# A fused image-and-text layer on one core: the first batch's chain rearranged, and the transposes of the loop put behind layer 1

## The chip, the core and the metric

The kernel runs on one core of a Trainium2 chip. The metric is device time of one execution in microseconds, all eight batches and all loads and stores included. Engines as the profile names them: PE (TensorE, with PEld its weight loads), DVE (VectorE), ACT (ScalarE), POOL (GpSimd), SP (SyncE, which issues most DMAs).

## What is computed

Inputs are eight RGB images of 256x256 and eight texts of 77x256. For every batch:

```
h  = concat(edge_map(x), txt)                       # 333 tokens of 256 features, f32
hn = layernorm(layernorm(h)) * ln_g + ln_b
m  = depthwise 3-tap mix of hn along the tokens (zero padding) + mix_b
u, xs, dec, sel, g = tanh/tanh/sigmoid/sigmoid/sigmoid of (m @ W + b)
states: s = dec * s + (1 - dec) * xs, along the tokens (64 features)
y  = (sel * states) @ Wso + bso
h1 = h + layernorm(h) + (g * y + (1 - g) * u) @ Wout + bout
out = h1 + three sign-weight layers (256 -> 1024 -> 1024 -> 256, relu between) of layernorm(h1)
```

The edge map is a grey image (three colours weighted), two 3x3 Scharr convolutions, their absolute values added and halved. k0, k1 and k2 are boolean matrices that stand for weights of +1 and -1.

## The kernel before, in words

Tokens are cut into tiles of 128, 128 and 77 rows (t = 0, 1, 2); the 256 features are two halves (f, or k where they are contracted). The order of work on every engine is written out by hand, one instruction stream per engine, tied by semaphores (`wait(engine, signal, batch, k)`).

Steady state: `step(b)` runs batch b's three sign-weight layers on PE (`layer1`, `layer2`, `layer3`, f16 pairs of a high and a low part, L1032 and L1033 in `both`, L1076), threads batch n = b+1's mixer between them, and prepares the tokens of batch t = b+2 on DVE and ACT. `layer1` and `layer2` have four parts q; each part's result leaves PSUM twice: ACT writes the high part (`h0_high`, `h1_high`, L481), DVE the low part (`h0_low`, `h1_low`, L794). In batch n's mixer the normalized tokens are transposed into PSUM tensor A (`transposes`, L953), between parts 2 and 3 of layer 1; ACT copies A twice (`to_feature_major` into hT, L448, with gain and bias; `middle_tap` into mid, L452), and DVE makes `mixT` from these with two instructions a half (`mix_before` L709, `mix_after` L714). Then come the matmuls `state_inputs`, `u_inputs`, `g_inputs` behind layer 2 part 0, the scan (`scan_states`), `state_output` (L1016), the blend on DVE (`blend`), `mixer_output` (L1025), `residual`, the second norm's statistics, the reciprocal root on POOL (`rsqrt2`, L392), ACT's `normalize2` (L442), and a second transpose on PE in the midst of layer 3. The edge map of batch t is 16 DVE instructions (`edges`, L611).

The first batches have no cover, so a prologue runs them in another form. PE is kept busy with throwaway matmuls (`keep_busy`, L975), then does batch 0's edge map as matmuls with band matrices (`conv_rows`, L978) and a correction for the rows at the seam of the two image halves (`conv_seam`, L981, three rows deep). The bands are made by ACT (`band_middle`, L529) and DVE (`band_outer`, L619 and L622) from the taps. DVE makes the grey image (`gray_green` L591, `gray_blue` L595) between these. Behind it come tokens (L628), statistics (L635), `rsqrt1` on POOL (L388), `normalize_first` (L686), the transposes, the mix, the mixer, the residual (L761), statistics (L767), `rsqrt2`, `normalize2_first` (L779), transposes, `x2_high`/`x2_low` (L477, L788), and then layer 1 of batch 0. The weights k0, k1, k2 (uint8) are turned into f16 between these: `w0_half` on DVE (L783), `w1_convert` on ACT (L525), w2 on POOL (L396). Batch 1's edge map and first norm are done in the prologue too (its `normalize(1, 1)`, L436, its res, L693).

## Time and profile before

| | us |
|---|---|
| median of 3 timed runs | 353.53 (353.45 to 356.59) |
| profiled execution, its own time | 354.74 |
| its span, first to last instruction | 352.9 |

The profiled execution took 1.84 us more than its span; that part lies outside the instructions. A line of the timeline gives the start, the time, engine, line, operation, output and inputs, count, and in brackets how long the engine sat idle before it and what released it. The time of several instructions in one line runs from the first start to the last end. A matmul in f32 counts as two instructions.

### The profile page before, as it was taken

To read this page: it belongs to the slowest core of one execution; us is meant where nothing else is said; L and a number is where in the kernel's file an instruction comes from. 1 tells how busy PE (TensorE), PEld (TensorE's weight loads), DVE (VectorE), ACT (ScalarE), POOL (GpSimd) and SP (SyncE) were. 2 spreads that over 40 slices of the span, in tenths; PEclk is the share of its full clock that TensorE was granted. 3 is DMA by queue.
4 is the path that set the end of the run, shared out by engine and by line. 5 is a ranking of instruction groups with operands and counts; after the bars stand their busy time and mean duration, and the time that the engine had idled before them with its cause. 6 is when DMAs were issued, how large, how long until landed. Compare 5 with 4: busy or idle time off the path is not lost.

```text
span 352.9 us, 6149 instructions
## 1 busy us (share of the span) xinstructions
PE 340.3 (96%) x2222; PEld 241.8 (69%) x2222; DVE 267.9 (76%) x586; ACT 157.2 (45%) x275; POOL 26.3 (7%) x43
## 2 busy tenths in 40 slices
PE   6989779999999999999999999999999999999996
PEld 5755646678766776678666776678667876678665
DVE  3767679996899779996999779996999773445212
ACT  4366856215743286216733385207732455033110
POOL 3040110010000200010000200020000200000000
PEclk9989999999999999999999999999999999999999
DMA  5850003100320014001220014001100010001001
GB/s 192 272 161 9 0 12 98 51 3 1 108 90 3 0 48 147 2 0 39 69 89 0 0 48 150 0 0 48 60 0 0 0 41 0 2 0 41 0 2 39
DMA packets 15731, 16.05 MB, mean 45 GB/s; under 512 B 2453, under 2 KB 13937, under 8 KB 15717
## 3 DMA queue, kind: packets, MB, share of 16 engines
q1 hardware_dynamic: 15264, 15.71, 13.7%
q8 instruction: 9, 0.15, 0.2%
q10 hardware_dynamic: 453, 0.15, 0.2%
q14 instruction: 5, 0.04, 0.0%
HBM read 9.96 MB, written 2.73 MB: 36 GB/s over the span
## 4 chain that ended last, share of the span: by engine, by line
PE 90%; issue 3%; DVE 3%; POOL 1%; DMA 1%; ACT 1%; ACTq 0%; DVEq 0%; POOLq 0%
PE psQ L1032 24%; PE psQ L1033 23%; PE psQ L1076 12%; PE psA L986 6%; PE psB L1025 5%; PE psB L986 5%; PE psB L993 3%; PE psA L953 3%; PE psQ L978 2%; PE psA L1016 2%; PE psB L997 2%; PE psQ L981 1%; DMA taps<-in_row_pack_dram 1%; PE psB L1033 1%; PE psB L1032 1%
## 5 line engine op out<-in xcount | busy, mean ns | idle before, releaser
L1032 PE MATMUL psQ<-r0h,w 128*128 128x333 f16 x512 | 145.9, 304 | 0.2 <-DVE r0l L794 0.2
L1033 PE MATMUL psQ<-r0l,w 128*128 128x333 f16 x512 | 145.8, 304 | 0.0
L1032 PEld LDWEIGHTS psQ<-r0h,w 128*128 128x128 f16 x512 | 49.5, 97 | 27.2 <-issue 3.7
L1033 PEld LDWEIGHTS psQ<-r0l,w 128*128 128x128 f16 x512 | 49.5, 97 | 24.0 <-issue 1.3
L611 DVE SCALAR_TENSOR_TENSOR edge<-gray,taps,edge 128x512 f32<-128x512 f32 x96 | 65.6, 744 | 0.2
L481 ACT ACTIVATE r1h<-psQ 128x666 f16<-128x666 f32 x32 | 23.2, 724 | 69.1 <-PE psQ L1033 69.1
L794 DVE SCALAR_TENSOR_TENSOR r1l<-psQ,r1h 128x666 f16<-128x666 f32 x32 | 27.2, 849 | 33.8 <-ACT r1h L481 33.8
L1076 PE MATMUL psQ<-w,r1h 128*128 128x256 f16 (+1 forms) x192 | 42.8, 273 | 0.0
L1076 PE MATMUL psQ<-w,r1l 128*128 128x256 f16 (+1 forms) x192 | 42.8, 273 | 0.0
L442 ACT ACTIVATE norm<-h,nmr,rs 128x256 f32<-128x256 f32 x21 | 11.1, 591 | 51.7 <-DVE nmr L774 51.7
L388 POOL TENSOR_TENSOR rs<-var,neg_half 128x3 f32<-128x3 f32 x16 | 13.4, 853 | 218.3 <-DVE var L671 218.3
L1032 PE MATMUL psQ<-x2h,w 128*128 128x333 f16 x96 | 27.6, 305 | 1.9 <-DVE r0l L794 1.1
L794 DVE SCALAR_TENSOR_TENSOR r0l<-psQ,r0h 128x666 f16<-128x666 f32 x24 | 20.4, 852 | 10.4 <-ACT r0h L481 10.3
L1033 PE MATMUL psQ<-x2l,w 128*128 128x333 f16 x96 | 27.6, 304 | 0.0
L481 ACT ACTIVATE r0h<-psQ 128x666 f16<-128x666 f32 x24 | 17.3, 727 | 13.8 <-PE psQ L1033 13.8
L1076 PEld LDWEIGHTS psQ<-w,r1h 128*128 128x128 f16 (+1 forms) x192 | 20.0, 104 | 2.3
L1076 PEld LDWEIGHTS psQ<-w,r1l 128*128 128x128 f16 (+1 forms) x192 | 20.0, 104 | 1.7
L986 PE MATMUL psA<-mixT,w_in 128*128 128x333 f32 x64 | 20.1, 456 | 0.0
L986 PE MATMUL psB<-mixT,w_in 128*128 128x333 f32 x64 | 19.5, 444 | 0.0
L1025 PE MATMUL psB<-w_out,zT 128*128 128x256 f32 (+1 forms) x84 | 19.3, 379 | 0.0
L1025 PEld LDWEIGHTS psB<-w_out,zT 128*128 128x128 f32 (+1 forms) x84 | 14.5, 175 | 3.2 <-DVE zT L738 0.2
L986 PEld LDWEIGHTS psB<-mixT,w_in 128*128 128x128 f32 x64 | 12.0, 189 | 6.1 <-issue 0.5
(116 smaller groups left out, 464.3 us busy)
## 6 DMA issues: line engine op xcount, KB each, us to landing
img<-in_x_dram SPq DMA_DIRECT2D x7, 768.0 KB, 4.8
gray<-gray SPq DMA_DIRECT2D x12, 225.8 KB
out_dram<-outb SPq DMA_DIRECT2D x8, 256.0 KB
k_raw<-in_L_ffn_k_dram SPq DMA_DIRECT2D x1, 1024.0 KB, 6.8
img<-in_x_dram SPq DMA_DIRECT2D x3, 256.0 KB, 5.1
w_in<-in_w_pack_dram SPq DMA_DIRECT2D x1, 704.0 KB, 4.2
h<-in_txt_dram SPq DMA_DIRECT2D x8, 77.0 KB
out_dram<-outb SPq DMA_DIRECT2D x8, 77.0 KB
```

What stands on the lines that cost most here:

```text
L388: nc.gpsimd.tensor_tensor(rs1[:, form], var1[:, form], neg_half[:], ALU.pow).then_inc(pow1.sem, 1)
L442: act_fn(norm2[:, t], h1[:, par, t], ACT.Identity, scale=rs2[:, t:t + 1], bias=nmr2[:, t:t + 1]).then_inc(norm2_ok.sem, 1)
L481: act_fn(dst[:, 2 * q:2 * q + 2, 0:S], src[:, :, 0:S], ACT.Relu).then_inc(done.sem, 1)
L611: V.scalar_tensor_tensor(edge[c][:], gray[:, par, dy, :, dx:dx + D], taps[:, tap:tap + 1], edge[c][:], ALU.mult, ALU.add).then_inc(edge_ac ...
L794: V.scalar_tensor_tensor(dst[:, 2 * q:2 * q + 2, 0:S], src[:, :, 0:S], 0.0, high[:, 2 * q:2 * q + 2, 0:S], ALU.max, ALU.subtract).then_inc ...
L953: last = nc.tensor.transpose(A[:, f, t * P:t * P + rows], src[0:rows, t, f * P:(f + 1) * P], ident[0:rows, 0:rows])
L986: last = mm(dst, w[:, k, f * P:(f + 1) * P], mixT[:, k], start=(k == 0), stop=(k == NF - 1))
L993: last = mm(Bk[:, 0, 0:S], w_sd[:, k], mixT[:, k], start=(k == 0), stop=(k == NF - 1))
L1025: last = mm(dst[0:rows, t // 2, (t % 2) * D:(t % 2 + 1) * D], lhs, w_out[:, k], start=(k == 0 and t != 1), stop=(k == NF - 1), skip_group_ ...
L1032: mm(dst, lhs, high[:, k, 0:S], start=first, stop=False)
L1033: return mm(dst, lhs, low[:, k, 0:S], start=False, stop=last)
L1076: last = mm(dst, r1[:, k, t * P:t * P + rows], w2[:, k], start=(k == 0 and part == 0 and t != 1), stop=(k == NH - 1 and part == 1), skip_g ...
```

## The change

- Seams: `seam_w` and `seam` get 128 rows (zeros but for three), POOL clears them.
- Loads: SP takes the taps and colours 0 and 2, ACT colour 1. k0 comes right behind the first seam rows, then k1; w_in (the mixer's weights) moves behind the second seam rows. ACT calls Sigmoid once on a one-column tile before its remaining DMAs.
- Order of the prologue on DVE and ACT: four band pairs before batch 0's grey image; all six middle bands before ACT's `gray_first`.
- Mix: `to_feature_major` and the `hT`, `mid`, `mixa` tensors are gone. ACT writes the middle tap straight into `mixT`; DVE corrects the two end tokens with a two-column add, then adds the two outer taps from PSUM A in place (`mix_taps`, three instructions a half instead of two). This holds for the prologue and for the loop.
- Prologue on PE: `state_and_u_first` starts with the first half of `mixT`; `mixer_output_first` writes three tiles to three PSUM banks; most of batch 1's last edge matmuls move from ahead of the state matmuls to behind `mixer_output_first`; `keep_busy(8)` becomes `keep_busy(4)`.
- Prologue on DVE: `blend_first` gives way to `blend`; residual and statistics alternate tile by tile; `w0_half(0)` moves ahead of batch 0's tokens, `w0_half(1)` behind the mix; batch 1's tokens go ahead of `x2_low`. On ACT `w1_convert` is cut in other places. On POOL the conversion of w2 moves from ahead of `rsqrt2(0)` to behind `rsqrt1(1)`.
- Loop on PE: all four parts of layer 1 run first, then the transposes of batch n. ACT's and DVE's mix instructions for both halves follow `h0_high(b, 3)` and `h0_low(b, 3)`.

```diff
+        FIRST_OUT = (A[:, 0, 0:D], A[:, 1, 0:D], Bk[:, 0, 0:D])
...
-            for c in range(3):
+            sp.dma_start(rows_all[:, 0:18], row_pack[0:18].partition_broadcast(P)).then_inc(ld_taps, 16)
+            for c in (0, 2):
                 sp.dma_start(img[:, 0, c], x[0, c].rearrange("(j p) w -> p j w", p=P)).then_inc(ld_colour[c], 16)
             sp.sem_inc(st_out.sem, st_out.start)
             load_image(1, 1)
             sp.wait_ge(h0_clear, 1)
...
+            sp.wait_ge(seam_clear, 2)
             load_seam(0)
-            sp.dma_start(w_in[:], w_pack.rearrange("(f p) n -> p f n", p=P)).then_inc(ld_win, 16)
+            sp.dma_start(k0_raw[:], k0.rearrange("(f p) n -> p f n", p=P)).then_inc(ld_k[0], 16)
             sp.dma_start(k1_raw[:], k1.rearrange("(f p) n -> p f n", p=P)).then_inc(ld_k[1], 16)
             load_seam(1)
-            sp.wait_ge(gray_clear, 4)
-            sp.dma_start(k0_raw[:], k0.rearrange("(f p) n -> p f n", p=P)).then_inc(ld_k[0], 16)
+            sp.dma_start(w_in[:], w_pack.rearrange("(f p) n -> p f n", p=P)).then_inc(ld_win, 16)
...
+            sp.wait_ge(gray_clear, 4)
...
+            nc.gpsimd.memset(seam[:], 0.0).then_inc(seam_clear, 1)
...
+            rsqrt2(0)
+            rsqrt1(1)
             pool.wait_ge(ld_k[2], 16)
             nc.gpsimd.tensor_scalar(w2[:], k2_raw[:], 2.0, -1.0, ALU.mult, ALU.add).then_inc(w_ready[2], 1)
-            rsqrt2(0)
-            rsqrt1(1)
...
-            def to_feature_major(n, f, done=1):
-
+            def middle_tap(n, f):
                 wait(act, pe_t1, n, f + 1)
-                act_fn(hT[:, f, 1:1 + S], A[:, f, 0:S], ACT.Identity,
-                       scale=col_g[:, f:f + 1], bias=col_b[:, f:f + 1]).then_inc(hT_ok.sem, done)
-
-            def middle_tap(n, f):
-                act_fn(mid[:, f], A[:, f, 0:S], ACT.Identity,
-                       scale=mid_scale[:, f:f + 1], bias=mid_bias[:, f:f + 1]).then_inc(mid_ok.sem, 1)
+                act_fn(mixT[:, f], A[:, f, 0:S], ACT.Identity,
+                       scale=mix_scale[:, f, 1:2], bias=mid_bias[:, f:f + 1]).then_inc(mid_ok.sem, 1)
...
                 h0_high(b, 2)
-                if mixer:
-                    to_feature_major(n, 0)
-                    middle_tap(n, 0)
                 h0_high(b, 3)
                 if mixer:
-                    to_feature_major(n, 1)
-                    middle_tap(n, 1)
+                    for f in range(NF):
+                        middle_tap(n, f)
                 if tokens:
...
+            act.dma_start(img[:, 0, 1], x[0, 1].rearrange("(j p) w -> p j w", p=P)).then_inc(ld_colour[1], 16)
+            act.wait_ge(table_set, 1)
+            act_fn(table_out[:], table_in[:], ACT.Sigmoid)
...
-            band_middle(0, 0)
+            for c in range(2):
+                for dx in range(3):
+                    band_middle(c, dx)
             gray_first(0, 0)
-            band_middle(0, 1)
-            band_middle(0, 2)
-            for dx in range(3):
-                band_middle(1, dx)
             wait(act, gray_sum, 0, 1)
             gray_first(1, 1)
             edge_fold_first(0, 0)
             edge_fold_first(0, 1)
             act.wait_ge(aff_set, 2)
             act.wait_ge(ld_k[1], 16)
-            w1_convert(0, 2)
+            w1_convert(0, 1)
             normalize_text_first()
-            act.wait_ge(ld_col, 16)
-            act.wait_ge(hT_clear, 2)
-            to_feature_major(0, 0, done=NF)
-            act.wait_ge(mid_const, 3)
-            middle_tap(0, 0)
-            act.wait_ge(first_hT, 1)
-            middle_tap(0, 1)
+            act.wait_ge(mid_const, 7)
+            for f in range(NF):
+                middle_tap(0, f)
             edge_fold_first(1, 0)
+            w1_convert(1, 2)
             gate_state(0)
             gate_u(0)
             gate_g(0)
-            w1_convert(2, NH)
+            w1_convert(2, NH - 1)
             normalize2_text_first()
             edge_fold_first(1, 1)
             act.wait_ge(sgn_set, 2)
             x2_high(0)
+            w1_convert(NH - 1, NH)
             normalize(1, 1)
...
+            def mix_taps(n, f):
+
                 wait(dve, mid_ok, n, f + 1)
-                V.scalar_tensor_tensor(mixa[:, f], hT[:, f, 0:S], col_mixw[:, f, 0:1], mid[:, f],
+                ends = mixT[:, f, 0:S:S - 1]
+                V.tensor_tensor(ends, ends, end_shift[:, f], ALU.add).then_inc(mix_a.sem, 1)
+                wait(dve, mix_a, n, 2 * f + 1)
+                V.scalar_tensor_tensor(mixT[:, f, 1:S], A[:, f, 0:S - 1], mix_scale[:, f, 0:1], mixT[:, f, 1:S],
                                        ALU.mult, ALU.add).then_inc(mix_a.sem, 1)
-
-            def mix_after(n, f):
-                wait(dve, mix_a, n, f + 1)
-                V.scalar_tensor_tensor(mixT[:, f], hT[:, f, 2:S + 2], col_mixw[:, f, 2:3], mixa[:, f],
+                wait(dve, mix_a, n, 2 * f + 2)
+                V.scalar_tensor_tensor(mixT[:, f, 0:S - 1], A[:, f, 1:S], mix_scale[:, f, 2:3], mixT[:, f, 0:S - 1],
                                        ALU.mult, ALU.add).then_inc(mix.sem, 1)
...
+            def residual_and_stats_first():
+
+                wait(dve, res_ok, 0, NT)
+                for k, t in enumerate(RESIDUAL_ORDER):
+                    wait(dve, pe_out, 0, k + 1)
+                    rows = P if t < 2 else TXT
+                    V.scalar_tensor_tensor(h1[0:rows, 0, t], FIRST_OUT[t][0:rows], nmr[0:rows, 0, 0, t:t + 1], res[0:rows, t],
+                                           ALU.add, ALU.add).then_inc(h1_ok.sem, 1)
+                    wait(dve, h1_ok, 0, k + 1)
+                    V.bn_stats(st2[:, t], h1[:, 0, t]).then_inc(ln2.sem, 1)
...
-                if mixer:
-                    mix_before(n, 0)
-                    mix_after(n, 0)
                 h0_low(b, 3)
                 if mixer:
-                    mix_before(n, 1)
-                    mix_after(n, 1)
+                    for f in range(NF):
+                        mix_taps(n, f)
                 if tokens:
                     edges(t, par, 0, 2)
                 h1_low(b, 0)
...
-            band_outer(0, 0)
+            for dx in range(3):
+                band_outer(0, dx)
+            band_outer(1, 0)
             dve.wait_ge(ld_colour[1], 16)
             gray_green(0, 0)
             dve.wait_ge(ld_colour[2], 16)
             dve.wait_ge(gray_clear, 2)
             gray_blue(0, 0)
-            band_outer(0, 1)
-            band_outer(0, 2)
-            for dx in range(3):
+            for dx in (1, 2):
                 band_outer(1, dx)
-            gray_green(1, 1)
-            gray_blue(1, 1)
             dve.wait_ge(ld_row, 16)
             V.tensor_scalar(sgn[:], s_in, 0.0, None, ALU.is_ge).then_inc(sgn_set, 1)
+            dve.wait_ge(ld_col, 16)
+            V.tensor_tensor(mix_scale[:], col_g.unsqueeze(2).to_broadcast([P, NF, 3]), col_mixw, ALU.mult).then_inc(mid_const, 1)
+            V.tensor_tensor(mix_shift[:], col_b.unsqueeze(2).to_broadcast([P, NF, 3]), col_mixw, ALU.mult).then_inc(mid_const, 1)
             dve.wait_ge(sgn_set, 1)
             V.tensor_scalar(sgn[:], sgn[:], 2.0, -1.0, ALU.mult, ALU.add).then_inc(sgn_set, 1)
+            dve.wait_ge(mid_const, 2)
...
+            gray_green(1, 1)
+            dve.wait_ge(mid_const, 4)
...
+            gray_blue(1, 1)
+            dve.wait_ge(mid_const, 5)
+            V.tensor_tensor(mid_bias[:], mid_bias[:], col_mixb, ALU.add).then_inc(mid_const, 2)
             V.tensor_tensor(s_mag[:], s_in, sgn[:], ALU.mult).then_inc(mag_set, 1)
-            dve.wait_ge(ld_col, 16)
...
+            norm1_stats_first(0, 2)
...
+            dve.wait_ge(ld_k[0], 16)
+            w0_half(0)
             dve.wait_ge(s_set, 1)
             V.tensor_tensor(s_all[:, 1:2], s_all[:, 0:1], rows_all[:, row_at["s"][0] + 2:row_at["s"][1]], ALU.mult).then_inc(s_set, 1)
-            norm1_stats_first(0, 2)
             for j in range(2):
                 tokens_first(0, j)
                 dve.wait_ge(first_tok, j + 1)
             norm1_bias(0, 0)
             normalize_first(0)
             residual_bias(0, 0)
-            second_half_feature_major()
-            mix_before(0, 0, first=True)
-            mix_after(0, 0)
-            mix_before(0, 1, first=True)
-            mix_after(0, 1)
-            norm1_residual(0)
+            dve.wait_ge(mid_const, 7)
+            for f in range(NF):
+                mix_taps(0, f)
+            w0_half(1)
+            norm1_residual(0, (0,))
             scan_states(0)
-            dve.wait_ge(ld_k[0], 16)
-            w0_half(0)
-            blend_first()
+            norm1_residual(0, (1, 2))
+            blend(0)
             dve.wait_ge(h1_clear, 1)
-            residual(0, 0, out_psum=A)
-            norm2_stats(0, 0)
+            residual_and_stats_first()
             moments_first(0, ln2, st2, mom2)
             norm2_variance(0, 1)
-            w0_half(1)
             norm2_bias(0)
             normalize2_first()
-            x2_low(0)
             for j in range(2):
                 tokens_first(1, j)
+            x2_low(0)
             norm1_stats_first(1, 2)
...
+            def state_and_u_first():
+
+                wait(pe, mix, 0, 1)
+                project_part(Bk[:, 0, 0:S], w_sd, 0, 0)
+                project_part(A[:, 0, 0:S], w_i, 0, 0)
+                wait(pe, mix, 0, 2)
+                project_part(Bk[:, 0, 0:S], w_sd, 0, 1).then_inc(pe_sd.sem, 1)
+                for k in range(NF):
+                    for half, (lo, hi) in enumerate(SEL_TOKENS):
+                        sel_mm = mm(Bk[half * SD:(half + 1) * SD, 1, 0:hi - lo], w_sel[:, k], mixT[:, k, lo:hi],
+                                    start=(k == 0), stop=(k == NF - 1))
+                        if k == NF - 1:
+                            sel_mm.then_inc(pe_sd.sem, 1)
+                project_part(A[:, 0, 0:S], w_i, 0, 1).then_inc(pe_u.sem, 1)
+                project(A[:, 1, 0:S], w_i, 1).then_inc(pe_u.sem, 1)
...
+            def mixer_output_first():
+
+                for k in range(NF):
+                    wait(pe, yz, 0, 3 * (k + 1))
+                    for t in RESIDUAL_ORDER:
+                        if k == 0 and t == 1:
+                            wait(pe, yz, 0, 4)
+                        rows = P if t < 2 else TXT
+                        last = mm(FIRST_OUT[t][0:rows], zT[:, k, t * P:t * P + rows], w_out[:, k],
+                                  start=(k == 0), stop=(k == NF - 1))
+                        if k == NF - 1:
+                            last.then_inc(pe_out.sem, 1)
...
-                for q in range(NPAIR - 1):
+                for q in range(NPAIR):
                     layer1(b, q)
                 if mixer:
                     transposes(norm, norm_ok, n, pe_t1)
-                layer1(b, NPAIR - 1)
                 layer2(b, 0)
...
-            for dx in range(3):
+            for dx in range(2):
                 conv_rows(1, 1, 0, dx)
-            conv_seam(1, 1, 0)
             pe.wait_ge(ld_win, 16)
-            state_inputs(0)
-            u_inputs(0)
+            state_and_u_first()
             g_inputs(0, (0,))
             pe.wait_ge(ld_wout, 48)
             state_output(0)
             g_inputs(0, (1,))
-            mixer_output(0, blended=(4, 6), dst=A)
+            mixer_output_first()
+            conv_rows(1, 1, 0, 2)
+            conv_seam(1, 1, 0)
             for dx in range(3):
                 conv_rows(1, 1, 1, dx)
             conv_seam(1, 1, 1)
-            keep_busy(8)
+            keep_busy(4)
             transposes_first(norm2, first_norm2, norm2_ok, pe_t2)
             keep_busy(2)
             pe.wait_ge(w_ready[0], 2)
```

## Rows read from the trace of the kernel before

**Rows 1.** The page: busy time and share of the span, all engines.
```profile
PE 340.3 (96%) x2222; PEld 241.8 (69%) x2222; DVE 267.9 (76%) x586; ACT 157.2 (45%) x275; POOL 26.3 (7%) x43
```

**Rows 2.** Chain of waits, in order of time: start, time, what.
```profile
279.25 0.66 PE psA L953 x6
...
318.41 0.57 PE psA L953 x6
```

**Rows 3.** Timeline of the loop, DVE, from layer 1 part 2 of one batch.
```profile
130.09 0.85 DVE L794 SCALAR_TENSOR_TENSOR r0l<-psB,r0h 128x666 f16<-128x666 f32 x1 [0.28 <-ACT r0h L481]
...
132.19 0.56 DVE L709 SCALAR_TENSOR_TENSOR mixa<-hT,cols,mid 128x333 f32<-128x333 f32 x1
132.78 0.57 DVE L714 SCALAR_TENSOR_TENSOR mixT<-hT,cols,mixa 128x333 f32<-128x333 f32 x1
133.26 0.85 DVE L794 SCALAR_TENSOR_TENSOR r0l<-psQ,r0h 128x666 f16<-128x666 f32 x1
...
135.10 1.41 DVE L611 SCALAR_TENSOR_TENSOR edge<-gray,taps,edge 128x512 f32<-128x512 f32 x2
```

**Rows 4.** Timeline of the same batch, a small DVE instruction and ACT.
```profile
154.66 0.16 DVE L645 TENSOR_TENSOR dif<-st 128x3 f32<-128x3 f32 x1
...
160.42 1.58 ACT L442 ACTIVATE norm<-h,nmr,rs 128x256 f32<-128x256 f32 x3 [7.65 <-DVE nmr L774]
```

**Rows 5.** Timeline of the prologue, PE.
```profile
1.52 4.67 PE L975 MATMUL psQ<-identw 128*128 128x128 f32 x26 [1.52 <-POOL identw L367]
7.97 2.86 PE L978 MATMUL psQ<-gray,band 128*128 128x256 f32 x12 [1.78 <-DVE gray L595]
...
19.88 0.90 PE L953 MATMUL psA<-identw,norm 128*128 128x128 f32 x6 [0.97 <-DVE norm L686]
20.71 1.13 PE L981 MATMUL psQ<-seam,seam_w 3*128 3x256 f32 x4
21.77 2.93 PE L978 MATMUL psQ<-gray,band 128*128 128x256 f32 x6
...
25.50 1.39 PE L993 MATMUL psB<-mixT,w_in 128*128 128x333 f32 x4
...
43.94 0.32 PE L1032 MATMUL psQ<-x2h,w 128*128 128x333 f16 x1 [0.74 <-DVE x2l L788]
```

**Rows 6.** Timeline of the prologue, DVE.
```profile
7.22 0.69 DVE L595 SCALAR_TENSOR_TENSOR gray<-img,gray_b 128x512 f32<-128x512 f32 x1
7.83 0.34 DVE L619 SCALAR_TENSOR_TENSOR band<-identw,taps,band 128x128 f32<-128x128 f32 x1
...
8.48 0.35 DVE L619 SCALAR_TENSOR_TENSOR band<-identw,taps,band 128x128 f32<-128x128 f32 x1
...
22.10 0.95 DVE L709 SCALAR_TENSOR_TENSOR mixa<-hT,cols,mid 128x333 f32<-128x333 f32 x1 [0.65 <-ACT mid L452]
...
34.40 0.51 DVE L752 TENSOR_TENSOR zT<-gyu,uT 128x333 f32<-128x333 f32 x1
...
37.66 1.07 DVE L767 BATCH_NORM_STATS2 st<-h 128x6 f32<-128x256 f32 x3
...
44.27 0.75 DVE L628 TENSOR_TENSOR h<-edge_abs 128x256 f32<-128x256 f32 x2
...
48.69 1.28 DVE L693 SCALAR_TENSOR_TENSOR res<-h,rs1p,rows_all 128x256 f32<-128x256 f32 x3
```

**Rows 7.** The page: DMA issues, KB each, us to landing.
```profile
w_in<-in_w_pack_dram SPq DMA_DIRECT2D x1, 704.0 KB, 4.2
```

**Rows 8.** Timeline of the prologue, ACT.
```profile
26.93 0.54 ACT L457 ACTIVATE dec<-psB,cols 64x333 f32<-64x333 f32 x1 [2.58 <-PE psB L993]
```

**Rows 9.** Timeline of the prologue, POOL.
```profile
20.80 1.90 POOL L396 TENSOR_SCALAR w<-k_raw 128x2048 f16<-128x2048 uint8 x1 [0.79 <-DMA k_raw<-in_L_ffn_k_dram]
39.36 1.76 POOL L392 TENSOR_TENSOR rs<-var,neg_half 128x3 f32<-128x3 f32 x1 [16.66 <-DVE var L770]
```

**Rows 10.** Windows of the prologue, PE: busy, granted clock, DMA share, GB/s.
```profile
22.00:23.00 1.00, 1.00 (x3) 0.50 0.25 84
```

More of the change, by code:

```diff
@@ L319, in load_seam @@
                     three = bass.AP(row.tensor, row.offset, [list(row.ap[0]), [1, 3], [1, D]])
-                    sp.dma_start(seam[:, n, slot], three).then_inc(seam_rows[n], 16)
+                    sp.dma_start(seam[0:3, n, slot], three).then_inc(seam_rows[n], 16)
             def store(n):
@@ L738, in blend, with residual @@
                     V.tensor_tensor(zT[:, f], gyu[:, f], uT[:, f], ALU.add).then_inc(yz.sem, 1)
[L740 to L754 removed]
+            def residual(n, par):
                 wait(dve, res_ok, n, NT)
@@ L981, in conv_seam, with project_part @@
                 mm(Q[j][:, c, 0:D], seam_w[:, c, j], seam[:, n, j], start=False, stop=True).then_inc(first_conv, 1)
+            def project_part(dst, w, f, k):
+                return mm(dst, w[:, k, f * P:(f + 1) * P], mixT[:, k], start=(k == 0), stop=(k == NF - 1))
             def project(dst, w, f):
@@ L1024, in mixer_output @@
                         lhs = zT[:, k, t * P:t * P + rows]
-                        last = mm(dst[0:rows, t // 2, (t % 2) * D:(t % 2 + 1) * D], lhs, w_out[:, k],
+                        last = mm(Bk[0:rows, t // 2, (t % 2) * D:(t % 2 + 1) * D], lhs, w_out[:, k],
                                   start=(k == 0 and t != 1), stop=(k == NF - 1), skip_group_check=True)
-                        if k == NF - 1 and t > 0:
+                        if k == NF - 1:
                             last.then_inc(pe_out.sem, 1)
```

71 lines of the change are left out of this document (22 added, 49 removed).

## The prediction

> **What bounds the kernel now.** I read the page first: PE is busy for 96% of the span [rows 1]. So the loop should be PE's, and an edit on another engine should cost nothing there. The chain of waits checks that. The second transposes (L953) of two successive batches start at 279.25 and 318.41, 39.16 apart; the first took 0.66 and the last 0.57 [rows 2]. The last belongs to a step in which DVE has no tokens to prepare. The missing 0.09 in the others is PE standing still for the third normalized tile. So the loop has a second bound, 0.09 us behind PE's own 39.07: DVE.
>
> The timeline of DVE shows where that bound comes from. From `h0_low` part 2 at 130.09 on, each DVE instruction begins as the one before ends [rows 3]; it goes on so through edges, scan, blend, statistics and residual, until the root on POOL lets ACT normalize at 160.42 to 162.00 [rows 4]. The third tile is ready just as PE gets to it. The reader is to see that DVE has no slack in that stretch: what is added there moves PE's transposes, and after them the next batch.
>
> The prologue is the other place. Layer 1 starts at 43.94 [rows 5]. Up to there one chain passes through all engines: grey image 7.91 [rows 6], edge matmuls 7.97, first transposes done at 20.78, mix, state matmuls at 25.50 [rows 5], the gates, blend, residual, second norm.
>
> **The change, part by part.** Sums go by the profiled execution, 354.74; the median of the timed runs is 1.21 lower, and I take that off at the end.
>
> *Loop, mix.* Before, a half's mix is two instructions, 0.59 from first to second and 0.48 from second to the next on DVE, 1.07 together [rows 3]. After, a small add stands ahead. An instruction of three columns lasts 0.16 [rows 4], and one that waits for its forerunner starts 0.03 after it ends (132.19 + 0.56 against 132.78) [rows 3]: 0.19 a half, 0.38 or 0.39 a batch. That A is read from PSUM changes nothing: `h0_low` reads PSUM too, at 0.85 for twice the columns [rows 3]. Bounds: 0.30 (0.15 a half, with no wait) and 0.8 (a PSUM read at the first mix's 0.95 a piece would be more, but that row has another reason, below). I take 0.39. What ACT saves (two passes over A a batch) is off this path.
>
> *Loop, transposes behind layer 1.* PE's work is the same in another order. mixT is then ready at 130.09 + 5.5 = 135.6, where PE can wait until 135.9 for the second half; it was ready at 135.19. Cost 0, with 0.3 of cover left; without it up to 0.4, which is the same 0.39 and not a second one, for the later wait at the norm shrinks by it. The edges begin 0.39 later. Steps 1 to 5 each grow by 0.39: **+1.95**. Step 6 has no tokens: 0.
>
> *Grey image.* Three more band pairs stand on DVE ahead of the grey image. Pairs follow each other at 0.65 (7.83, 8.48) [rows 6]: +1.95. The matmuls wait for it, as they do now [rows 5]. The seams with 128 rows should take the 0.24 of the band matmuls (12 in 2.86) where four three-row ones took 1.13 [rows 5]; eight stand ahead of the first transposes: −0.4. Sum **+1.5**. Bounds: 0 (if the colours land late anyway; no row shows them late) and 1.95. The moved `w0_half(0)` (1.2) fits ahead of the tokens if k0 lands by 15.8; it is issued behind the seam rows, by my estimate near 11.3, it is 512 KB, and w_in took 4.2 for 704 KB from that place [rows 7]: 15.5 at the latest. If it lands later, up to 0.6 is lost. w_in is needed near 24 and issued near 15. The table load and the DMAs behind it are covered by the wait for the taps; the second load vanishes out of an idle time of 2.58 on ACT [rows 8]: 0.
>
> *From the transposes' end E (20.78) to layer 1.* Four pieces.
> - E to ACT's first gate: 26.93 − 20.78 = 6.15 [rows 5, 8]. After: middle tap 0.7, mix 0.19 + 0.59 + 0.48 for one half and 0.19 + 0.59 + 0.57 for the other, so 3.35, and one remaining state product 0.56: 3.95. −2.2. This also holds that PE does only four of the ten edge instructions first.
> - First gate to blended second half, 34.91 [rows 6, 8]: 8.0. PE's seven products stay and only the order closes up: 7.7. −0.3.
> - Blend to last statistics, 34.91 to 38.73 [rows 6]: 3.8. Three tiles each signalled by itself and DVE alternating: 3.1. −0.7.
> - The root: 1.76 [rows 9], where its like takes 0.9. It overlapped `w0_half(1)`, which moves away. −0.9.
> Sum **−4.1**. Bounds −3.0 (DVE and PE collide in the new orders) and −4.9 (also the conv matmuls at half clock, below).
>
> *Batch 0's layer 1.* DVE prepares batch 1's tokens before `x2_low` in a wait: −0.67, two adds whose span is 0.75 [rows 6]. The mix adds 0.39. But the conversion of w2 on POOL, 1.90 [rows 9], now starts as the last root ends, while DVE has res to make (1.28, two operands in SBUF) [rows 6], and part 3 of layer 1 waits for the `h0_low` behind it. What such an overlap does is in the rows: the mix at 22.10 took 0.95 where its like takes 0.56, and it ended 0.35 after the conversion did (20.80 + 1.90 = 22.70) [rows 3, 6, 9]. So I let DVE stand until the conversion ends: 1.90 less some 0.3 = +1.6. Bounds 0 and 1.9. Sum **+1.3**.
>
> The Trainium skill (SBUF — State Buffer, Who interferes with whom) says that GpSimd and a VectorE instruction with two SBUF inputs take turns on one port pair, each for its whole instruction. By that rule the sum is the one above; the row at 22.10 agrees (0.95). Without the rule it would be 1.6 less.
>
> *The clock.* At 22.00 to 23.00 the granted clock is 0.50, 1.2 GHz, and six band matmuls took 2.93 [rows 5, 10] where six of the twelve at 7.97 took about 1.5. PE had idled 0.97 and then run short transposes and three-row seams. The idle of 1.78 ahead of the first matmuls brought no such drop. After the change two idle times are longer: between the throwaway matmuls' end at 6.19 and the grey image, 3.6, and in batch 0's layer 1, where parts 0 to 2 end 3.4 after the start and part 3 starts at 7.8: 4.4. One cold stretch costs 2.93 − 1.5 = 1.4. Bounds: 0 and 1.4 for the first, 0 and 2.8 for the second. I take one stretch, **+1.4**.
>
> The page TensorE: Matmul & The Clock Gate of the Trainium skill (The HAM clock gate) has an idle PE fall back to 1.2 GHz. By it both waits would bring a cold stretch, which is the rival of the slower side; the drop in the trace came with PE mostly busy, so the row does not settle it.
>
> Sum: 1.95 + 1.5 − 4.1 + 1.3 + 1.4 = +2.05, so 356.8 in the profiled execution's terms and **355.6** as a median, 0.6% above before. About 1% is what a measurement of this kernel can tell from no change, so this is "the same", with the weight on the slower side.
>
> **The rivals.**
> 1. *The chain's gain stays* (no conversion in DVE's way, no cold stretch): 1.95 + 1.5 − 4.1 − 0.3 = −0.95, 352.6. For it: the 1.78 wait left the clock alone. Against: the row at 22.10. Chance 0.25.
> 2. *DVE's small add is hidden in the loop, too*: −1.95 more, 350.6; if the grey image's delay is no delay either, 349.1. For it: PE's 96%. Against: the 0.09 and DVE without gaps. Chance 0.13.
> 3. *Slower: both waits drop the clock*, and the second holds it down over layer 2's first parts. Place: PE, from part 3 of batch 0's layer 1. Price 1.4 more than forecast for it and 1.4 for the first: 358.4. It decides when PE is behind DVE in batch 0; by my sum DVE leads PE by only 0.2 there, so nearly the whole price counts. Chance 0.20.
> 4. That the change doesn't do what it says: the seams' zeros or the last edge matmuls cannot make a wait vanish; I fold this into 1.
>
> **How the numbers follow.** The forecast has 0.42, rivals 1 to 3 have 0.25, 0.13 and 0.20. Its own range is 354.2 to 357.0 (a cold stretch less or more). The range for 8 in 10 runs from rival 2's nearer value to rival 3's: 350.3 to 358.5. Faster by over 1% (under 350.0) needs rival 2's farther value: 0.10. Slower by over 1% (over 357.1): rival 3 and the forecast's upper edge, 0.20. Within 1%: 0.70.
>
> **What would show it.** Successive second transposes 39.55 apart with some 0.5 of PE idle ahead of their third tile (39.07 apart: the loop's step is wrong). Grey image near 9.7. First gate 4 after the transposes' end. Root at 0.9. In batch 0, a DVE instruction of well over its usual time beside w2's conversion, and PE idle about 4.4 ahead of part 3. Granted clock 0.50 in one of the two stretches. The prediction is wrong if layer 1 starts later than 43, or if batch 0 takes no longer than before.

## The result: 0.9% slower, and the profile after

The changed kernel took 358.48 us (median of 20 runs, 356.69 to 360.89), the kernel before 355.0 beside it (20 runs, 353.29 to 358.27): a ratio of 1.0087, 95% interval 1.006 to 1.0113. That is more than these runs' noise and less than the 1% that stood as the bound of "the same". The three runs shown before the prediction (353.53) lay at the low end; twenty put the median of before 1.5 us higher.

The profiled execution of the changed kernel took 358.44, its span is 356.3, 3.4 above before. Over all runs the time outside the span is 2.1 in the changed kernel and 1.9 in the one before, so 0.2 of the difference stands in no line of the trace; where it comes from was not found. The page, share of the span by engine:

```profile
PE 341.1 (96%) x2214; PEld 243.3 (68%) x2214; DVE 271.6 (76%) x604; ACT 149.2 (42%) x260; POOL 26.6 (7%) x43
```

PE is as busy as before [rows 1], which tells nothing of where the time went. The prologue on PE (timeline: start, time, engine, line, instruction, count, idle time ahead of it and releaser), against [rows 5]:

```profile
9.61 4.54 PE L958 MATMUL psQ<-gray,band 128*128 128x256 f32 x12 [2.57 <-DVE gray L587]
...
22.23 0.90 PE L933 MATMUL psA<-identw,norm 128*128 128x128 f32 x6 [1.16 <-DVE norm L678]
...
26.59 0.81 PE L964 MATMUL psB<-mixT,w_in 128*128 128x333 f32 x2
...
40.77 0.90 PE L933 MATMUL psA<-identw,norm 128*128 128x128 f32 x6 [0.60 <-DVE norm L759]
...
42.90 0.32 PE L1044 MATMUL psQ<-x2h,w 128*128 128x333 f16 x1 [0.74 <-DVE x2l L768]
...
50.75 0.43 PE L1044 MATMUL psQ<-x2h,w 128*128 128x333 f16 x1 [4.28 <-DVE r0l L774]
```

(`...` stands for lines left out.) The band matmuls start 1.64 later and the first twelve take 4.54 instead of 2.86. The first transposes end at 23.13 (20.78 before). Layer 1 nevertheless starts at 42.90, 1.04 earlier. Then PE stands still for 4.28 ahead of layer 1's part 3 (the line at 50.75), waiting for `h0_low`.

The prologue on DVE, against [rows 6]:

```profile
8.87 0.69 DVE L587 SCALAR_TENSOR_TENSOR gray<-img,gray_b 128x512 f32<-128x512 f32 x1
...
25.95 0.56 DVE L697 SCALAR_TENSOR_TENSOR mixT<-psA,mix_scale,mixT 128x332 f32<-128x332 f32 x1
...
34.60 0.51 DVE L721 TENSOR_TENSOR zT<-gyu,uT 128x333 f32<-128x333 f32 x1
...
38.16 0.43 DVE L747 BATCH_NORM_STATS2 st<-h 128x6 f32<-128x256 f32 x1
...
46.69 1.85 DVE L671 SCALAR_TENSOR_TENSOR nmr<-mom,rs 128x3 f32<-128x3 f32 x1 [0.65 <-POOL rs L390]
...
48.66 1.28 DVE L685 SCALAR_TENSOR_TENSOR res<-h,rs1p,rows_all 128x256 f32<-128x256 f32 x3
```

The grey image starts 1.65 later. The second half of the mix ends 3.38 after the transposes. The one to look at is L671 at 46.69: three columns, 1.85 us, where its like takes 0.16. POOL's timeline tells why, against [rows 9]:

```profile
39.22 0.85 POOL L394 TENSOR_TENSOR rs<-var,neg_half 128x3 f32<-128x3 f32 x1 [16.69 <-DVE var L750]
...
46.64 1.90 POOL L400 TENSOR_SCALAR w<-k_raw 128x2048 f16<-128x2048 uint8 x1
```

The root of the second norm is down to 0.85. The conversion of w2 starts at 46.64 and ends at 48.54; the small DVE instruction, which reads two operands in SBUF, starts 0.05 later and ends at 48.54 too. ACT's first gate, against [rows 8]:

```profile
27.43 0.54 ACT L454 ACTIVATE dec<-psB,cols 64x333 f32<-64x333 f32 x1 [1.46 <-PE psB L964]
```

It comes 4.30 after the transposes' end, where it was 6.15. PE's windows (busy, granted clock, DMA share, GB/s), against [rows 10]:

```profile
10.00:11.00 1.00, 1.00 (x4) 0.50 0.00 0
...
14.00:15.00 1.00, 1.00 (x6) 1.00 1.09 373
...
51.00:52.00 1.00, 1.00 (x5) 0.50 0.26 79
...
55.00:56.00 1.00, 1.00 (x10) 1.00 0.73 221
```

Two stretches at 0.50, 1.2 GHz: one from 10 to 13 under the band matmuls, one from 51 to 54 under part 3, the transposes and the start of layer 2. Between 14 and 50 every window is at 1.00. The kernel before had one stretch in its profile, from 22 to 25. (Such a stretch at half clock is called a cold stretch below.) The loop on DVE, against [rows 3]:

```profile
132.10 0.85 DVE L774 SCALAR_TENSOR_TENSOR r0l<-psB,r0h 128x666 f16<-128x666 f32 x1 [0.28 <-ACT r0h L478]
...
134.19 0.85 DVE L774 SCALAR_TENSOR_TENSOR r0l<-psQ,r0h 128x666 f16<-128x666 f32 x1
134.95 0.15 DVE L692 TENSOR_TENSOR mixT<-mixT,end_shift 128x2 f32<-128x2 f32 x1
135.14 0.56 DVE L694 SCALAR_TENSOR_TENSOR mixT<-psA,mix_scale,mixT 128x332 f32<-128x332 f32 x1
135.74 0.56 DVE L697 SCALAR_TENSOR_TENSOR mixT<-psA,mix_scale,mixT 128x332 f32<-128x332 f32 x1
...
137.48 1.41 DVE L603 SCALAR_TENSOR_TENSOR edge<-gray,taps,edge 128x512 f32<-128x512 f32 x2
```

The small add at 134.95 holds its successor up by 0.19, and the two halves take 2.53, from 134.95 to 137.48, instead of 2 x 1.07, without a gap. The second transposes of two batches on PE, against [rows 2]:

```profile
124.36 0.90 PE L933 MATMUL psA<-identw,norm 128*128 128x128 f32 x6
...
163.91 0.89 PE L933 MATMUL psA<-identw,norm 128*128 128x128 f32 x6
```

They start 39.55 apart instead of 39.16.

So the sum of the trace is: layer 1 starts 1.04 earlier; from there to the end of batch 0's second transposes 42.81 instead of 40.15, +2.66; five steps of 39.54 instead of 39.16, +1.88; the last steps +0. That is +3.5 for a span that grew by 3.4.

### The profile page after: what moved, and what is told of

Same layout as the page of the kernel before. It is cut to its first block, busy times and chain, and to the rows that moved or that the text cites. A ratio compares the mean times of both kernels' runs of the same rounds, so it can differ in the third digit from the quotient of the medians.

```text
span 356.3 us, 6119 instructions
## 1 busy us (share of the span) xinstructions
PE 341.1 (96%) x2214; PEld 243.3 (68%) x2214; DVE 271.6 (76%) x604; ACT 149.2 (42%) x260; POOL 26.6 (7%) x43
## 4 chain that ended last, share of the span: by engine, by line
PE 89%; DVE 5%; issue 2%; DMA 1%; POOL 1%; ACT 1%; DVEq 0%; POOLq 0%
PE psQ L1044 24%; PE psQ L1045 24%; PE psQ L1088 12%; PE psB L1037 5%; PE psA L969 5%; PE psB L969 4%; PE psA L933 3%; PE psB L976 2%; PE psQ L958 2%; PE psA L1028 1%; PE psB L980 1%; PE psB L1045 1%; PE psB L1044 1%; DMA rows_all<-in_row_pack_dram 1%; DVE nmr L671 1%
## 5 line engine op out<-in xcount | busy, mean ns | idle before, releaser
L1045 PE MATMUL psQ<-x2l,w 128*128 128x333 f16 x96 | 28.4, 312 | 0.0
L1037 PE MATMUL psB<-w_out,zT 128*128 128x256 f32 (+1 forms) x84 | 20.7, 386 | 0.2
L969 PE MATMUL psA<-mixT,w_in 128*128 128x333 f32 x60 | 18.9, 455 | 0.0
```

The source lines that it names most:

```text
L969: last = mm(dst, w[:, k, f * P:(f + 1) * P], mixT[:, k], start=(k == 0), stop=(k == NF - 1))
L1037: last = mm(Bk[0:rows, t // 2, (t % 2) * D:(t % 2 + 1) * D], lhs, w_out[:, k], start=(k == 0 and t != 1), stop=(k == NF - 1), skip_group_c ...
L1045: return mm(dst, lhs, low[:, k, 0:S], start=False, stop=last)
```

## The experiments

Every run lists its span and mean granted clock, and the clocks fall on levels. The one profile at 1.0 has no window at 0.50, the five at 0.995 or 0.994 have one cold stretch, the five at 0.99 have two. The two at 0.985 and 0.986 have two as well, the first of them twice as long. So spans are compared at the same mean clock, though the stretches need not lie in the same place. Median spans in us, with the number of runs (0.999 is put with 1.0, 0.993 and 0.994 with 0.995, 0.989 with 0.99). At one level the kernel before scatters by over 3 us (351.9 to 355.3 at 0.995), the changed kernel by 0.1 there (354.6 to 354.7); levels with one or two runs say little.

| kernel | clock 1.0 | 0.995 | 0.99 | lower | median time |
|---|---|---|---|---|---|
| before (the runs beside the experiments) | 352.0 (23) | 353.1 (36) | 354.7 (2) | 355.6 (12) | 354.7 to 354.9 |
| changed | none | 354.7 (6) | 356.3 (17) | 358.2 (3) | 358.48, 358.10 |
| w2 behind the blend | none | 353.5 (5) | 354.5 (5) | none | 356.12 |
| more throwaway matmuls | none | 354.8 (7) | 355.7 (3) | none | 356.97 |
| grey image in the old order | none | 353.6 (2) | 355.2 (8) | none | 357.33 |
| no end correction | none | none | 354.2 (4) | 356.0 (6) | 357.22 |
| old place of the transposes | none | 354.0 (1) | 355.8 (5) | 356.9 (5) | 358.15 |
| end tokens on ACT | none | 352.8 (1) | 354.7 (4) | 355.9 (5) | 357.02 |
| three edits | 348.7 (5) | 350.3 (8) | 351.8 (3) | none | 352.19, 352.09 |
| before with w2 late | none | 354.0 (5) | 355.6 (4) | 358.4 (1) | 356.65 |
| five edits | 348.6 (3) | 349.9 (3) | none | none | 351.03 |

### w2's conversion out of DVE's way

```diff
             rsqrt1(0)
+            pool.wait_ge(ld_k[2], 16)
+            wait(pool, yz, 0, 6)
+            nc.gpsimd.tensor_scalar(w2[:], k2_raw[:], 2.0, -1.0, ALU.mult, ALU.add).then_inc(w_ready[2], 1)
             rsqrt2(0)
             rsqrt1(1)
-            pool.wait_ge(ld_k[2], 16)
-            nc.gpsimd.tensor_scalar(w2[:], k2_raw[:], 2.0, -1.0, ALU.mult, ALU.add).then_inc(w_ready[2], 1)
```

> The changed kernel, with the conversion of w2 on POOL moved from behind the root of batch 1's first norm to a place behind batch 0's blend (it waits for the blended features), ahead of the second root. Theory (the conversion holds DVE's two-input instructions up, and PE with them): the small nmr instruction (1.85 us in the changed kernel) goes back to 0.16, PE's wait ahead of layer 1 part 3 of batch 0 falls from 4.3 to about 2.6 us, and the kernel is 1.6 us faster than the changed one (span near 354.7 with two cold stretches), or up to 3.3 where the cold stretch of layer 2 goes too. The root of the second norm stays at 0.85, layer 1 starts as before near 42.9. Rival (the long nmr is only a wait put down to the wrong thing, the start of layer 1 part 3 is set by the norm of batch 1): under 0.3 us. Rival 2 (the conversion in its new place holds the residual and the statistics up): layer 1 starts over 1 us later.

Ratio to before 1.0019 (0.9993 to 1.0045). The same small instruction on DVE:

```profile
47.19 0.16 DVE L672 SCALAR_TENSOR_TENSOR nmr<-mom,rs 128x3 f32<-128x3 f32 x1 [0.66 <-POOL rs L390]
```

And PE, start of layer 1 and of its part 3:

```profile
43.39 0.32 PE L1045 MATMUL psQ<-x2h,w 128*128 128x333 f16 x1 [0.74 <-DVE x2l L769]
...
49.71 0.32 PE L1045 MATMUL psQ<-x2h,w 128*128 128x333 f16 x1 [2.74 <-DVE r0l L775]
```

0.16 instead of 1.85, and a wait of 2.74 instead of 4.28: 6.32 from the start of layer 1 to part 3 instead of 7.85. At a clock of 0.995 the span is 1.2 shorter, at 0.99 1.8. The stretch at half clock in batch 0 did not go in this profile, but half of the runs have one stretch only, where 6 of 26 of the changed kernel have. The first rival falls. The second (a cost in the new place) was not seen: the second root took 0.85 and layer 1 starts 19.77 after the transposes, as in the changed kernel.

The same edit the other way, on the kernel before:

```diff
             rsqrt1(0)
-            pool.wait_ge(ld_k[2], 16)
-            nc.gpsimd.tensor_scalar(w2[:], k2_raw[:], 2.0, -1.0, ALU.mult, ALU.add).then_inc(w_ready[2], 1)
             rsqrt2(0)
             rsqrt1(1)
+            pool.wait_ge(ld_k[2], 16)
+            nc.gpsimd.tensor_scalar(w2[:], k2_raw[:], 2.0, -1.0, ALU.mult, ALU.add).then_inc(w_ready[2], 1)
```

> The kernel before with only the conversion of w2 moved behind the root of batch 1's first norm, as the change has it. Theory: the nmr instruction behind that root takes 1.8 us instead of 0.16, part 3 of batch 0's layer 1 starts 1.7 us later than at 50.94, less 0.4 that the mix at 22.10 gains; 1.3 us slower than before, and up to 3 where a cold stretch follows the longer wait. Rival (the change's other edits made the place harmful): same as before within 0.3.

Ratio 1.0049 (1.0014 to 1.0085). DVE, then PE, of that kernel:

```profile
48.44 1.85 DVE L679 SCALAR_TENSOR_TENSOR nmr<-mom,rs 128x3 f32<-128x3 f32 x1 [0.65 <-POOL rs L388]
```

```profile
52.50 0.40 PE L1032 MATMUL psQ<-x2h,w 128*128 128x333 f16 x1 [2.69 <-DVE r0l L794]
```

The long instruction is there in a kernel that has nothing else of the change, and part 3 starts at 52.50 instead of 50.94. At 0.995 and at 0.99 the span is 0.9 longer, where 1.3 was expected. So this edit alone costs 0.9 us at the same clock. None of its ten runs was at 1.0, where 23 of the 73 of before are. That it makes a cold stretch more frequent is likely by this, but ten runs do not settle it.

### The clock ahead of the band matmuls

```diff
-            keep_busy(13)
+            keep_busy(22)
```

> The changed kernel with 22 pairs of throwaway matmuls at the start instead of 13, so that PE has hardly any idle time before the grey image. Theory (the 2.6 us of idle time ahead of the band matmuls lower the clock): no granted clock of 0.5 at 10 to 13 us, the first twelve band matmuls take 2.8 instead of 4.5 us, and the kernel is 1.7 us faster than the changed one. Rival (the clock falls there whatever PE did just before, or the band matmuls wait for the throwaway ones): no gain, or up to 0.5 us slower.

Ratio 1.0057 (1.0028 to 1.0086). PE's first lines:

```profile
1.55 7.29 PE L955 MATMUL psQ<-identw 128*128 128x128 f32 x44 [1.55 <-POOL identw L370]
9.64 2.86 PE L958 MATMUL psQ<-gray,band 128*128 128x256 f32 x12 [0.80 <-DVE gray L587]
```

The twelve matmuls take 2.86 after an idle time of 0.80, and the median is 1.5 below the changed kernel's. At one stretch the span is the changed kernel's (354.8 against 354.7), and seven of its ten runs have one stretch, where six of 26 of the changed kernel have. So the edit takes a stretch away in most runs and does nothing else. The changed kernel was run once more, beside the last versions below:

> The changed kernel itself, once more, beside the others on the same chip. Theory: 0.8% to 1.0% slower than before; at a mean granted clock of 0.995 its span is 354.7 against 353.0 of before (+1.7), and the rest of the difference is that most of its runs have one stretch at half clock more. Rival (the difference is the same at every clock, 3.4): 356.4 at 0.995.

Ratio 1.0098 (1.0062 to 1.0135), and 354.6 in the one run at 0.995. That run is the profiled one, and its band matmuls were

```profile
9.59 2.86 PE L958 MATMUL psQ<-gray,band 128*128 128x256 f32 x12 [3.47 <-DVE gray L587]
```

at full clock after 3.47 of idle time. The wait ends where it did before (9.59 against 9.61); it is longer because the throwaway matmuls took 4.58 here and 5.49 in the first profile. So a wait of this length does not lower the clock in every execution. Its length does matter: of the thirteen profiles, the six that wait 0.80 to 1.78 ahead of the band matmuls have no half clock there, and of the seven that wait 2.04 to 4.60 six have it, all but this one. What else decides was not found. The rival (3.4 us at every clock) falls: at the same clock the change costs 1.6, the rest of the 3.4 is one stretch more. Against the runs of before that have no stretch at all (352.0) the changed kernel's with one are 2.7 longer.

### The grey image

On ACT and DVE one band part, the grey image, then the other bands, as in the kernel before; the loads stay as changed.

```diff
-            for dx in range(3):
-                band_outer(0, dx)
-            band_outer(1, 0)
+            band_outer(0, 0)
             dve.wait_ge(ld_colour[1], 16)
             gray_green(0, 0)
...
             gray_blue(0, 0)
-            for dx in (1, 2):
+            band_outer(0, 1)
+            band_outer(0, 2)
+            for dx in range(3):
                 band_outer(1, dx)
```

> The changed kernel with the band pairs and the grey image in the order of the kernel before on ACT and DVE (loads as in the changed kernel). Theory (three band pairs ahead of the grey image delay it by 1.95 us less some waiting): the grey image is ready near 7.8 instead of 9.56, layer 1 starts 1.7 us earlier from that alone and 3.4 us earlier where the cold stretch at 10 to 13 us goes with the shorter idle time. Rival (the colours' landing sets the grey image): under 0.5 us.

Ratio 1.0067 (1.0039 to 1.0094). At either clock the span is 1.1 below the changed kernel's, not 1.7. ACT's first grey instruction, then DVE's two:

```profile
6.13 0.63 ACT L417 ACTIVATE gray_a<-img 128x512 f32<-128x512 f32 x1 [0.79 <-DMA img<-in_x_dram]
```

```profile
6.87 0.69 DVE L585 SCALAR_TENSOR_TENSOR gray_b<-img,gray_a 128x512 f32<-128x512 f32 x1 [0.65 <-ACT gray_a L417]
7.69 0.69 DVE L589 SCALAR_TENSOR_TENSOR gray<-img,gray_b 128x512 f32<-128x512 f32 x1
```

ACT waits 0.79 for the first colour, which SP issues behind the taps here (second in its queue, 0.47 later). The grey image is ready at 8.38: 1.2 earlier than changed, 0.5 later than before. So putting the bands back gains 1.2, and in that order the new order of the loads costs 0.5; this second number is read from ACT's wait, no run tried the loads alone. In the changed kernel itself no colour is waited for (the first line is of the kernel before, the others of the changed one):

```profile
4.93 0.18 DVE L868 TENSOR_SCALAR taps<-rows_all 128x18 f32<-128x18 f32 x1 [4.93 <-DMA rows_all<-in_row_pack_dram]
```

```profile
4.70 0.18 DVE L845 TENSOR_SCALAR taps<-rows_all 128x18 f32<-128x18 f32 x1 [4.70 <-DMA rows_all<-in_row_pack_dram]
...
8.05 0.68 DVE L583 SCALAR_TENSOR_TENSOR gray_b<-img,gray_a 128x512 f32<-128x512 f32 x1
```

```profile
6.67 0.61 ACT L417 ACTIVATE gray_a<-img 128x512 f32<-128x512 f32 x1
```

There nearly the whole 1.65 is the three band pairs' 1.95, less 0.23 by which the taps come earlier. PE's wait ahead of the band matmuls was only 1.00 in the profile of the old order, and no cold stretch stood there; still eight of its ten runs have two stretches, so the expected 3.4 was seen in few.

### The loop: the small add, and the place of the transposes

```diff
-                ends = mixT[:, f, 0:S:S - 1]
-                V.tensor_tensor(ends, ends, end_shift[:, f], ALU.add).then_inc(mix_a.sem, 1)
-                wait(dve, mix_a, n, 2 * f + 1)
                 V.scalar_tensor_tensor(mixT[:, f, 1:S], A[:, f, 0:S - 1], mix_scale[:, f, 0:1], mixT[:, f, 1:S],
-                                       ALU.mult, ALU.add).then_inc(mix_a.sem, 1)
+                                       ALU.mult, ALU.add).then_inc(mix_a.sem, 2)
```

> The changed kernel without the two-column add on the first and last token of each half of the mix (left out: the correction of these tokens' shift for the zero padding, in the prologue and in the loop). Theory (DVE has no slack, so the loop grew by the add's 0.19 a half): successive second transposes are 39.16 apart again instead of 39.54, so 5 x 0.38 and some 0.4 in the prologue and batch 0, 2.3 us faster than the changed kernel. Rival (the loop grew because the mix comes later, behind part 3, or because of PE's order): intervals stay at 39.5.

Ratio 1.0061 (1.003 to 1.0093). Second transposes of two batches on PE:

```profile
123.56 0.82 PE L930 MATMUL psA<-identw,norm 128*128 128x128 f32 x6
...
162.71 0.82 PE L930 MATMUL psA<-identw,norm 128*128 128x128 f32 x6
```

39.15 apart. At 0.99 the span is 2.1 below the changed kernel's, where 2.3 was expected; six of its ten runs stand at a lower clock than that. The transposes alone:

```diff
-                for q in range(NPAIR):
+                for q in range(NPAIR - 1):
                     layer1(b, q)
                 if mixer:
                     transposes(norm, norm_ok, n, pe_t1)
+                layer1(b, NPAIR - 1)
```

> The changed kernel with batch n's transposes back between parts 2 and 3 of layer 1 (all else as changed). Theory (in the loop the order on PE costs nothing, as DVE is the limit; in batch 0 the transposes fall into PE's wait instead of behind it): second transposes stay 39.54 apart, PE's wait ahead of part 3 splits in two, layer 2 part 0 of batch 0 starts 0.6 to 1.1 us earlier, and the clock falls in it less often; 0.5 to 2 us faster than the changed kernel. Rival (the new order itself makes the loop longer): intervals fall below 39.5.

Ratio 1.008 (1.0047 to 1.0114). PE in batch 0, and the second transposes of two batches:

```profile
50.25 1.34 PE L933 MATMUL psA<-identw,norm 128*128 128x128 f32 x6 [0.26 <-ACT norm L438]
54.28 0.32 PE L1044 MATMUL psQ<-x2h,w 128*128 128x333 f16 x1 [2.69 <-DVE r0l L774]
...
127.34 0.89 PE L933 MATMUL psA<-identw,norm 128*128 128x128 f32 x6
...
166.89 0.90 PE L933 MATMUL psA<-identw,norm 128*128 128x128 f32 x6
```

39.55 apart, as changed: the order on PE costs the loop nothing. The wait in batch 0 is split in 0.26 and 2.69. (This profile is of the longest run, 361.50 us, whose band matmuls start only at 12.07; only distances between its lines are read here, all of them behind that delay.) At 0.99 the span is 0.5 shorter, but ten of its eleven runs have two stretches or more, where 20 of 26 of the changed kernel have, so the median hardly moves. The hoped-for effect on the clock did not come.

The same relief for DVE with nothing left out: ACT writes the two end tokens with a bias of their own (`end_bias`, which DVE fills once in the prologue), and the add on DVE goes, both in the loop alone.

```diff
+                act_fn(mixT[:, f, 0:1], A[:, f, 0:1], ACT.Identity,
+                       scale=mix_scale[:, f, 1:2], bias=end_bias[:, f, 0:1])
+                act_fn(mixT[:, f, S - 1:S], A[:, f, S - 1:S], ACT.Identity,
+                       scale=mix_scale[:, f, 1:2], bias=end_bias[:, f, 1:2]).then_inc(mid_ok.sem, 1)
+                act_fn(mixT[:, f, 1:S - 1], A[:, f, 1:S - 1], ACT.Identity,
+                       scale=mix_scale[:, f, 1:2], bias=mid_bias[:, f:f + 1]).then_inc(mid_ok.sem, 1)
```

> The changed kernel with the first and last token's middle tap in the loop written by ACT with a bias of their own (two one-column instructions more a half on ACT), and no two-column add on DVE in the loop; the prologue keeps the add. Nothing is left out. Theory (only DVE's 0.38 a batch counts, ACT has room): intervals of 39.16 and 2.0 us faster than the changed kernel, as without the add. Rival (ACT's extra instructions delay the mix or the edges): intervals over 39.3.

Ratio 1.0052 (1.0013 to 1.009). ACT for one half, and PE:

```profile
133.86 0.35 ACT L454 ACTIVATE mixT<-psA,end_bias,mix_scale 128x1 f32<-128x1 f32 x1
134.09 0.35 ACT L456 ACTIVATE mixT<-psA,end_bias,mix_scale 128x1 f32<-128x1 f32 x1
134.33 0.64 ACT L458 ACTIVATE mixT<-psA,mid_bias,mix_scale 128x331 f32<-128x331 f32 x1
```

```profile
125.20 0.83 PE L947 MATMUL psA<-identw,norm 128*128 128x128 f32 x6
...
164.36 0.83 PE L947 MATMUL psA<-identw,norm 128*128 128x128 f32 x6
```

39.16 apart, with 0.47 a half more on ACT, and 1.6 off the span at 0.99 (1.9 at 0.995, by one run). Besides, the time outside the span is 1.8 here, 2.1 in the changed kernel. The theory holds.

### Together

> The changed kernel with three edits together: w2's conversion behind the blend, the grey image in the order of before, and the end tokens on ACT in the loop. Nothing is left out. Theory (the three costs are separate, on one chain each): layer 1 starts near 40.2, part 3 waits 2.7 instead of 4.3, intervals 39.16: 1.5 to 3 + 1.6 + 2.0 us faster than the changed kernel, a span of 348 to 351, so 0.5% to 1.2% faster than the kernel before. Rival (the gains hide behind each other, because PE in batch 0 waits for batch 1's norm anyway): span over 352.

Median 352.19, ratio 0.9886 (0.9828 to 0.9943), from four runs; so it was run again.

> The kernel with all three edits once more, with more rounds, beside the changed kernel on the same chip. Theory: 1.0% to 1.2% faster than the kernel before, spans 348.7, 350.4 and 351.8 for mean granted clocks of 1.0, 0.995 and 0.99. Rival (the four runs of before were a lucky share of clocks): less than 0.6% faster.

Ratio 0.9916 (0.9886 to 0.9947), twelve runs, median 352.09. PE, start of layer 1 and of part 3, in a profile without any stretch at half clock:

```profile
40.35 0.32 PE L1061 MATMUL psQ<-x2h,w 128*128 128x333 f16 x1 [0.74 <-DVE x2l L783]
...
46.67 0.32 PE L1061 MATMUL psQ<-x2h,w 128*128 128x333 f16 x1 [2.74 <-DVE r0l L789]
```

The spans are 348.7, 350.3 and 351.8 for none, one and two stretches, as expected, and 3.3 below before at 1.0 (a clock that the changed kernel never had, so this is against the kernel before alone). The ratio says 0.5% to 1.1% faster: a little short of the expected, as more runs of before stood at 1.0 in this comparison, and at its edge it leaves the rival's 0.6% open.

```diff
-            keep_busy(13)
+            keep_busy(16)
...
-                for q in range(NPAIR):
+                for q in range(NPAIR - 1):
                     layer1(b, q)
                 if mixer:
                     transposes(norm, norm_ok, n, pe_t1)
+                layer1(b, NPAIR - 1)
```

> The kernel with all three edits (w2's conversion behind the blend, the grey image in the old order, end tokens on ACT), and two more for the clock: the transposes of batch n back between parts 2 and 3 of layer 1, and 16 pairs of throwaway matmuls at the start. Nothing is left out. Theory (each stretch at half clock costs some 1.2 to 1.7 us, and PE's wait in batch 0 broken by the transposes does not lower it as often): more of its runs at a granted clock of 1.0, median 0.5 to 1.5 us below the kernel with three edits. Rival (the wait in batch 0, 2.7 us, is short enough already, or the clock falls there anyway): the same within 0.5.

Median 351.03, ratio 0.9893 (0.9855 to 0.9931), six runs. PE in batch 0:

```profile
44.64 1.34 PE L950 MATMUL psA<-identw,norm 128*128 128x128 f32 x6 [0.26 <-ACT norm L440]
47.12 0.32 PE L1061 MATMUL psQ<-x2h,w 128*128 128x333 f16 x1 [1.15 <-DVE r0l L789]
```

The wait is broken into 0.26 and 1.15, and layer 2 still ran at half clock from 47 to 51 in this profile. Its median is 1.06 below the other's, within the expected 0.5 to 1.5, but its span without a stretch is the same 348.6. With six runs, three of them at 1.0, whether it has fewer stretches than the kernel with three edits (5 of 16 at 1.0) stays open.

## Why the prediction was right, and where its sum was not

The forecast was 355.6 and "the same, with the weight on the slower side"; measured is 358.48, 0.02 inside the upper edge of the range, a change of +3.48 where +2.05 was summed. That it was "the same" and not slower by 1%, and that the range held, is luck in good part: the time is that of rival 3.

*DVE as the second bound of the loop* was right: 39.55 was predicted, 39.55 is the trace. The run without the add (39.15) and the one with ACT's (39.16) show that it is DVE's 0.19 a half and nothing else; the run with the old transposes (39.55) shows the order on PE to be free. The loop's +1.95 is +1.88. Rival 2 falls.

*w2's conversion* was right in mechanism: 1.85 for an instruction of 0.16, part 3 at 7.85 from layer 1's start where 7.8 was summed. DVE's instruction and POOL's end at the same 48.54. With that the trace agrees with the rule of the Trainium skill (SBUF — State Buffer, Who interferes with whom) that the two engines take turns on a port pair for a whole instruction. The instruction held up is the small one ahead of `res`, not `res`. Of the +1.6 that was summed for it the span shows 1.2 and 1.8 when it is undone in the changed kernel (at 0.995 and 0.99), and 0.9 when it is done alone in the kernel before. The whole of batch 0, 1.3 and one cold stretch of 1.4, was +2.7 in the sum and is +2.66. Rival 1, without either, falls.

*The grey image* was mis-sized, +1.5 where at full clock it is +0.8. The image is 1.65 later, nearly 1.95 for the bands less 0.23 for the earlier taps, and from the band matmuls to the transposes' end it took 11.98 in the run at full clock there instead of 12.81: this stretch, with the 128-row seams in it, gives back 0.8 instead of 0.4.

*From the transposes to layer 1* was mis-sized, −4.1 where it is 19.77 against 23.16, −3.4. First gate: 4.30, not 3.95, as the second state product starts 0.08 after the mix (26.59 against 26.51) and takes 0.81 where 0.56 was summed. Gate to blend 7.68, as summed. Blend to last statistics 3.48, not 3.1. The root 0.85, as summed. The 0.7 that is lost here and the 0.7 too much at the grey image cancel, which is luck: in the second profile of the changed kernel, at full clock up to there, layer 1 starts at 41.35, where the sum says 43.94 + 1.5 − 4.1 = 41.34. Nor is all of the 3.4 the new order's. The cold stretch of the kernel before lies in this piece: its mix ended at 24.73,

```profile
24.16 0.57 DVE L714 SCALAR_TENSOR_TENSOR mixT<-hT,cols,mixa 128x333 f32<-128x333 f32 x1
```

and PE reached the state matmuls at 25.50, behind edge matmuls at half clock [rows 5]. By my estimate from these two times up to 0.8 of the 3.4 is that stretch, which the changed kernel does not have there.

*The number of cold stretches* is the step that failed. I took one of the two; most runs of the changed kernel have both (17 of 26 at 0.99, 3 below). That is worth 1.6, and it is what the sum lacks: 2.05 + 1.6 is 3.65. Rival 3 named both stretches, and its mechanism is the one measured, but its second one at 2.8 was too dear; its 358.4 meets the measured time because the 1.4 too much and the 1.21 wrongly taken off cancel. Half clock follows both waits in this trace, but the run with 3.47 us of idle time and full clock shows that the length of the wait alone does not decide. The rule of the Trainium skill (TensorE: Matmul & The Clock Gate, The HAM clock gate), that an idle PE falls back to 1.2 GHz, agrees with both waits of the first profile, and not with the 3.47 us of the second.

*The step to the median* failed by itself: I took 1.21 off because three runs of before lay so far below the profiled one. Twenty lie at 355.0. Had I taken nothing off, the forecast would have been 356.8.

## What to carry to other kernels

Look for an engine that works without gaps from the start of one wait to its end: it is a bound even where another is busy for 96%, and the small stall of the busy one (0.09 a batch here) gives it away. When an instruction moves on an idle engine, ask what it shares with the engines that are not idle. And where the clock is granted in two levels, compare runs of the same mean clock first: the same edit looked like 1.6 or 3.4 us, depending on which runs stood on either side.

## What was not expected of the hardware

An idle time of 3.47 ahead of the band matmuls was followed by full clock in one execution of the changed kernel, one of 2.57 by half clock in another. In the profile of the five edits the clock fell in batch 0 although PE's longest wait there was 1.15. From a clock of 1.0 to 0.995, and from there to 0.99, the span grows by 0.9 to 1.9 us (1.1 and 1.6 before, 1.6 changed). What decides within that was not found.

Two small things besides. A DVE instruction over three columns can take 1.85 us while POOL converts. And the seams' matmuls were faster with the zeros added: in the chain of waits, four of three rows took 1.06 and two 0.62 to 0.64; with 128 rows four took 0.86 and two 0.43 to 0.45.
